# Expert sums built turned: features on the partitions, 512 tokens moving

### Which function is being tuned?

```python
x = x + 0.5 * _L0_ffn_ref(_layernorm(x), gate_w, w_gate, w_up, w_down, sw_gate, sw_up, sw_down)
x = x + _L0_attn_ref(_layernorm(x), Wq, Wk, Wv, Wo, learnable_bias, softmax_offset)
x = x + 0.5 * _L0_ffn_ref(_layernorm(x), gate_w, w_gate, w_up, w_down, sw_gate, sw_up, sw_down)

# _L0_ffn_ref: E, K, H, I = 64, 6, 256, 176; CAP = 32 tokens per expert
scores = softmax(x @ gate_w.T)
topk_w, topk_i = top_k(scores, K)
g = einsum('ech,ehi->eci', buf, w_gate)      # buf: the tokens of each expert
u = einsum('ech,ehi->eci', buf, w_up)
y = einsum('eci,eih->ech', silu(g) * u, w_down)
out_slots = y[flat_i, slot] * (flat_w * valid)[:, None]
shared = silu(x @ sw_gate) * (x @ sw_up) @ sw_down
return out_slots.reshape(T, K, H).sum(axis=1) + shared
```

### Which lines change?

`combine` and `shared_down` swap their operands. `y` (or the shared down weights) is the stationary operand, 128 features at a time, and `select` (or the shared hidden rows) moves with 512 tokens. A chunk has 8 sum matmuls of 512 columns in place of 16 of 256, and banks 0 to 3 hold two halves of the tokens by two halves of the features, features on partitions. After the last chunk ScalarE and VectorE copy the four banks into `xnT`, 16 transposes turn them back into banks 4 to 7, and VectorE adds those to x. In the first layer the transposes of the following projections move from banks 6 and 7 to 2 and 3, and the first two tiles' projections wait for x before their first product.

```diff
@@ -204,7 +204,7 @@
         if t >= 2:
             take(t - 2)
         act.wait_ge(s.xnT_psum, t + 1)
-        act.copy(m.xnT[:, :, t * P:t * P + P], m.bank[6 + t % 2][:, 0:KC * P].rearrange("p (c n) -> p c n", c=KC))\
+        act.copy(m.xnT[:, :, t * P:t * P + P], m.bank[2 + t % 2][:, 0:KC * P].rearrange("p (c n) -> p c n", c=KC))\
            .then_inc(s.xnT_act, 1)
 
     def take(t):
@@ -240,12 +240,12 @@
         pe.wait_ge(s.xnT_act, t + 1)
         if t >= 2:
             pe.wait_ge(qkv_copied, 2 * (t - 1))
+        else:
+            pe.wait_ge(x_ready, t + 1)
         rows = slice(t * P, t * P + P)
         for c in range(KC):
             pe.matmul(m.bank[4 + t % 2][:, :], m.xnT[:, c, rows], w_qkv[:, c, 0:2 * DM],
                       start=(c == 0), stop=(c == KC - 1))
-        if t < 2:
-            pe.wait_ge(x_ready, t + 1)
         for c in range(KC):
             ins = pe.matmul(m.bank[t % 2][:, 0:DM], m.xnT[:, c, rows], w_qkv[:, c, 2 * DM:3 * DM],
                             start=(c == 0), stop=(c == KC - 1))
@@ -352,9 +352,9 @@
         sh_up_banks = [(bank[4 + 2 * (k % 2)], bank[5 + 2 * (k % 2)]) for k in range(4)] + [(bank[2], bank[3])] * 2
         gu_banks, rows_bank, y_bank = bank[4:6], bank[6], bank[7]
 
-        def sums(t):
-
-            return bank[t // 2][:, t % 2 * DM:t % 2 * DM + DM]
+        def sumsT(half, c):
+
+            return bank[2 * half + c]
 
         out_tiles = w.out.rearrange("b s d -> (b s) d").rearrange("(b t p) d -> b p t d", p=P, t=2)
         x_tiles = w.x.rearrange("(t p) d -> t p d", p=P)
@@ -515,6 +515,9 @@
                 if n == 0:
                     shared_silu(5)
             weigh(NC - 1)
+            for half in range(2):
+                act.wait_ge(sumT_psum, 2 * half + 1)
+                act.copy(m.xnT[:, 0, half * 512:half * 512 + 512], sumsT(half, 0)[:, :]).then_inc(sumT_act, 1)
             if first:
                 project_tiles_scalar(act, m, after, qkv_psum, qkv_copied)
 
@@ -637,10 +640,14 @@
             select_tokens(NC - 1)
             low(NC - 1)
 
+            for half in range(2):
+                vec.wait_ge(sumT_psum, 2 * half + 2)
+                vec.tensor_copy(m.xnT[:, 1, half * 512:half * 512 + 512], sumsT(half, 1)[:, :]).then_inc(sumT_vec, 1)
+
             for b in range(4):
                 vec.wait_ge(sum_psum, b + 1)
                 tiles = m.x[:, 2 * b:2 * b + 2, :].rearrange("p t d -> p (t d)")
-                vec.scalar_tensor_tensor(out=tiles, in0=bank[b][:, :], scalar=0.5, in1=tiles,
+                vec.scalar_tensor_tensor(out=tiles, in0=bank[4 + b][:, :], scalar=0.5, in1=tiles,
                                          op0=ALU.mult, op1=ALU.add).then_inc(x_ready, 1)
                 if first:
                     vec.wait_ge(x_ready, b + 1)
@@ -684,10 +691,10 @@
 
             def shared_down(half):
                 pe.wait_ge(sh_hT_ready, 3 * half + 3)
-                for t in range(4):
+                for c in range(KC):
                     for part in range(3):
-                        ins = pe.matmul(sums(4 * half + t), sh_hT[0:SH[part], part, t * P:t * P + P],
-                                        m.sh_down[0:SH[part], part, :], start=(part == 0 and t % 2 == 0), stop=False,
+                        ins = pe.matmul(sumsT(half, c)[:, :], m.sh_down[0:SH[part], part, c * P:c * P + P],
+                                        sh_hT[0:SH[part], part, :], start=(part == 0), stop=False,
                                         skip_group_check=True)
                 ins.then_inc(sh_y_psum, 1)
 
@@ -750,18 +757,30 @@
                                     slots[slot].hi[:, e * DM:(e + 1) * DM], start=False, stop=True)
                 ins.then_inc(y_psum, 1)
 
-            def combine(n, tiles):
+            def combine(n, halves):
 
                 pe.wait_ge(select_ready, n + 1)
                 pe.wait_ge(y_low_ready, n + 1)
-                for t in tiles:
-                    for part in range(2):
-                        ins = pe.matmul(sums(t), select[:, n % 2, t * P:t * P + P], y[:, n % 2, part, :],
-                                        start=False, stop=(n == NC - 1), skip_group_check=True)
-                    if n == NC - 1 and t % 2 == 1:
+                for half in halves:
+                    for c in range(KC):
+                        for part in range(2):
+                            ins = pe.matmul(sumsT(half, c)[:, :], y[:, n % 2, part, c * P:c * P + P],
+                                            select[:, n % 2, half * 512:half * 512 + 512],
+                                            start=False, stop=(n == NC - 1), skip_group_check=True)
+                        if n == NC - 1:
+                            ins.then_inc(sumT_psum, 1)
+                if halves[-1] == 1 and n < NC - 1:
+                    ins.then_inc(combined, 1)
+
+            def turn_sums(half):
+                pe.wait_ge(sumT_act, half + 1)
+                pe.wait_ge(sumT_vec, half + 1)
+                for t in range(4 * half, 4 * half + 4):
+                    for c in range(KC):
+                        at = t % 2 * DM + c * P
+                        ins = pe.transpose(bank[4 + t // 2][:, at:at + P], m.xnT[:, c, t * P:t * P + P], m.ident[:, :])
+                    if t % 2 == 1:
                         ins.then_inc(sum_psum, 1)
-                if tiles[-1] == NT - 1 and n < NC - 1:
-                    ins.then_inc(combined, 1)
 
             rows_in(0)
             for n in range(NC):
@@ -773,13 +792,15 @@
                 if n == 1:
                     shared_down(1)
                 if n >= 2:
-                    combine(n - 2, range(0, 4))
+                    combine(n - 2, (0,))
                 hidden(n)
                 if n >= 2:
-                    combine(n - 2, range(4, 8))
+                    combine(n - 2, (1,))
                 down(n)
-            combine(NC - 2, range(NT))
-            combine(NC - 1, range(NT))
+            combine(NC - 2, (0, 1))
+            combine(NC - 1, (0, 1))
+            for half in range(2):
+                turn_sums(half)
             if first:
                 project_tiles_tensor(pe, m, after, attention_loaded, x_ready, qkv_psum, qkv_copied)
```

More of the change, by code:

```diff
@@ L232, in turn @@
         for c in range(KC):
-            ins = pe.transpose(m.bank[6 + t % 2][:, c * P:c * P + P], m.xn[:, t, c * P:c * P + P], m.ident[:, :])
+            ins = pe.transpose(m.bank[2 + t % 2][:, c * P:c * P + P], m.xn[:, t, c * P:c * P + P], m.ident[:, :])
         ins.then_inc(s.xnT_psum, 1)
@@ L332, in feed_forward @@
          xgT_psum, xgT_ready, gu_psum, silu_ready, h_ready, hT_psum, hT_ready,
-         y_psum, y_high_ready, y_low_ready, select_ready, combined, sum_psum,
+         y_psum, y_high_ready, y_low_ready, select_ready, combined, sumT_psum, sumT_vec, sumT_act, sum_psum,
          x_ready, out_stored, place_ready, weight_index_ready,
@@ L341, in feed_forward @@
              "xgT_psum xgT_ready gu_psum silu_ready h_ready hT_psum hT_ready "
-             "y_psum y_high_ready y_low_ready select_ready combined sum_psum "
+             "y_psum y_high_ready y_low_ready select_ready combined sumT_psum sumT_vec sumT_act sum_psum "
              "x_ready out_stored place_ready weight_index_ready "
```

### Where does the old version spend its time?

The page is one execution under the profiler, slowest core; times in us unless marked ns, Lnnn a source line. Parts: engine busy times, 40 slices in busy tenths (PEclk is TensorE's granted clock), DMA queues, the critical chain, the costliest instruction groups (busy, mean ns, idle before and its releaser), DMA issues. The chain is left out here.

```text
span 499.5 us, 10893 instructions
## 1 busy us (share of the span) xinstructions
PE 436.2 (87%) x3456; PEld 276.2 (55%) x3456; DVE 300.0 (60%) x1135; ACT 222.7 (45%) x590; POOL 149.8 (30%) x402
## 2 busy tenths in 40 slices
PE   3998899999979739898988888887779979999996
PEld 1745366666555426555555556554563527565655
DVE  6283234434364857989998999995818422444443
ACT  6220101111135358989998989895533010111110
POOL 2002343434000652444545353520000332444400
PEclk9999899999999956999999999999969999999999
DMA  8999389999790029614006000000051616999952
GB/s 254 360 378 361 114 300 385 357 337 344 224 139 2 0 87 369 242 28 59 0 0 86 1 0 1 0 1 1 0 206 53 225 40 249 361 349 346 347 190 84
DMA packets 27628, 85.90 MB, mean 172 GB/s; under 512 B 6723, under 2 KB 16580, under 8 KB 23492
## 3 DMA queue, kind: packets, MB, share of 16 engines
q1 hardware_dynamic: 20288, 78.03, 48.4%
q0 software_dynamic: 2560, 4.21, 2.8%
q10 hardware_dynamic: 4740, 3.15, 2.0%
HBM read 80.92 MB, written 4.46 MB: 171 GB/s over the span
## 5 line engine op out<-in xcount | busy, mean ns | idle before, releaser
L1094 PE MATMUL bank<-ident,at_probs 128*128 128x128 f32 x384 | 68.9, 292 | 18.2 <-ACT at_probsT L948 8.3
L436 POOL DMA_INDIRECT ff_xg<-rows,ff_gather_index x32 | 32.1, 1004 | 158.0 <-PE bank L717 69.8
L759 PE MATMUL bank<-ff_y,ff_select 128*128 128x256 f32 x512 | 75.1, 291 | 0.0
L508 ACT ACTIVATE ff_y<-bank,ff_slot_weight 128x256 fp32r<-128x256 f32 x32 | 15.2, 474 | 113.8 <-PE bank L748 113.8
L759 PEld LDWEIGHTS bank<-ff_y,ff_select 128*128 128x128 f32 x512 | 64.7, 190 | 2.2 <-issue 1.1
L1094 PEld LDWEIGHTS bank<-ident,at_probs 128*128 128x128 f32 x384 | 41.2, 144 | 41.3 <-ACT at_probs L959 15.0
L959 ACT ACTIVATE at_probs<-scratch,at_neg_max 128x256 f32<-128x256 f32 x128 | 63.5, 496 | 0.0
L1024 DVE CUSTOM_DVE_ANT_0 scratch<-bank,spare,at_neg_offset 128x256 f32<-128x256 f32 x128 | 61.5, 480 | 0.0
L957 ACT ACTIVATE at_probs<-scratch,at_neg_max 128x128 f32<-128x128 f32 x128 | 50.3, 393 | 15.7 <-DVE at_neg_max L1024 15.3
L615 DVE TENSOR_TENSOR ff_h<-bank,ff_gsilu 128x176 f32<-128x176 f32 x32 | 10.9, 342 | 69.9 <-ACT ff_gsilu L500 69.9
L1022 DVE CUSTOM_DVE_ANT_0 scratch<-bank,spare,at_neg_offset 128x128 f32<-128x128 f32 x128 | 44.6, 348 | 11.8 <-issue 9.6
(11 more groups left out here) (132 smaller groups left out, 706.6 us busy)
## 6 DMA issues: line engine op xcount, KB each, us to landing
w_gu<-in_w_gu SPq DMA_DIRECT2D x24, 1408.0 KB, 13.8
w_lo<-in_w_lo SPq DMA_DIRECT2D x24, 512.0 KB, 14.6
spare<-in_w_gu SPq DMA_DIRECT2D x4, 1408.0 KB, 11.3
scratch<-in_w_gu SPq DMA_DIRECT2D x4, 1408.0 KB, 10.7
w_hi<-in_w_hi SPq DMA_DIRECT2D x24, 192.0 KB, 16.6
spare<-bias_rows_dram SPq DMA_DIRECT2D x32, 128.0 KB, 5.2
rows<-xn ACTq DMA_DIRECT2D x2, 1024.0 KB, 19.8
spare<-in_w_lo SPq DMA_DIRECT2D x4, 512.0 KB, 12.5
```

What stands on the lines that cost most here:

```text
L436: pool.indirect_dma_start(out=xg[:, n % AHEAD, :], out_offset=None, in_=w.rows, in_offset=bass.IndirectOffsetOnAxis(ap=gather_index[:, n:n ...
L759: ins = pe.matmul(sums(t), select[:, n % 2, t * P:t * P + P], y[:, n % 2, part, :], start=False, stop=(n == NC - 1), skip_group_check=True)
L1094: ins = pe.transpose(probs_banks[a][:, j * P:j * P + P], probs[:, (2 * p + a) % 8, j * P:j * P + P], m.ident[:, :])
```

### How long did it take before?

| | |
|---|---|
| time, median of 3 runs | 499.6 us (496.66 to 500.44) |
| time of the profiled execution | 501.27 us |
| its span | 499.5 us |
| TensorE matmul (PE) busy | 436.2 us, 87% |
| VectorE (DVE) busy | 300.0 us, 60% |
| ScalarE (ACT) busy | 222.7 us, 45% |
| GpSimd (POOL) busy | 149.8 us, 30% |
| L759 PE, the sums: matmuls, busy | 512, 75.1 us |
| L728 PE, gate and up | 384, 35.2 us |
| L643 DVE adds to x, in the last layer | 4, 2.48 us |
| granted TensorE clock, 80 to 140 us | 1.00 |

### Faster or slower?

Run time went up by 0.73%.

The changed kernel takes 503.28 us (median of 12 runs, 500.73 to 506.3), the kernel before 500.08 us (12 runs, 496.66 to 502.71). The ratio is 1.0073, with a 95% interval of 1.0038 to 1.0109: slower by 1.9 to 5.5 us. Ratios go by executions in the chip's usual, fast state; one slow execution, 503.82 us of the turned sums without the way back, is left out of its ratio.

The account below looks back on a forecast made before the run. The prediction took TensorE to limit the expert loop. From 499.6 us it subtracted 6.6 for shorter sums in two layers and added 4.0 for later adds, giving 497.0; it predicted 497.2 us, 8 times in 10 between 493.5 and 501.5.

Parts of the forecast that it names:

- the price of a start: Expert loop's sum matmuls: each start costs about 0.02 us beyond its columns, and turning removes eight starts per chunk.
- the second group: Later sum matmuls of a chunk, 102.82 to 103.97 us: about 0.2 us shorter, about 3 us per layer over fourteen chunks.
- run of sums that closes a layer: The closing 32 sums after the loop, 4.10 us before: another 0.3 us saved per layer.
- The first group is free: Earlier sums of a chunk: shortening them becomes waiting for VectorE's copy of the next rows, gaining 0.05 us at most.
- The end of a layer: After the last chunk's sums begin: first add at 2.7 us instead of 0.7, 2.0 later per layer, 4.0 in all.
- Weights in time: Weight transfers for the expert loop: they land before they are needed, with no time added.
- The other side: Whole kernel, slower side: 512 columns cost twice 256 (0.254 us), loop gains nothing, tails stay: 503.6 us; no separate chance.

### Why was the prediction wrong?

**The cause of the measured outcome.** The way back after the last chunk is the loss, and the loop gave almost nothing to pay for it. With the way back (copies, 16 transposes, adds from other banks) put on the old sums the kernel took 503.39 us against 499.47 (ratio 1.0099, 1.0062 to 1.0135); with the turned sums and no way back it took 498.83 (ratio 0.9996, 0.9968 to 1.0025). By the two traces of the change itself, the loop gives 0.4 us per layer and the way to the first add costs 1.83 us per layer. Two layers make 2 x (1.83 - 0.4) = 2.9 us, inside the 1.9 to 5.5 us of the measured ratio, 1.0073 (1.0038 to 1.0109).

**The step that failed: the price of a start.** The forecast gave the loop 6.6 us in two layers; it gave 0.8 by the traces. The forecast rested on eight weight loads in 1.01 us, 0.127 us per sum matmul: it set 0.107 us for the columns against it and took the other 0.02 us for a cost of each start, eight of which would be saved per chunk. The single records say otherwise. Within a group of the loop, matmuls of 256 columns start 0.120 us apart and those of 512 columns 0.233 to 0.236: halving the number of starts saves about 0.005 us for each pair. What made the mean high is in part a price per group: the first distance of a group is 0.08 us longer (0.200 against 0.120, and 0.317 against 0.234), and so is the step from the last sum to the next product (0.209, and 0.316). Both groups are still there after the change and pay it as before. So the second group, forecast to become 0.2 us shorter, became 0.02 us shorter (from 1.15 to 1.13 us), and a chunk 0.03 us.

In the uninterrupted run of sums that closes a layer a start does cost more: 512 columns settle at 0.227 us there, against 0.240 for two of 256, 0.013 us per pair, and the 256 further columns take 0.107 us, as forecast. That run became 0.18 us shorter (4.10 to 3.92), where 0.3 was forecast. Why the loop's groups of four do not reach 0.227 us is not shown.

The forecast was also larger than its own prices allow. A group loses four starts, 0.08 us at 0.02 each, or 8 x 0.127 - 4 x 0.22 = 0.14 us by its two matmul times, and not 0.2. Over fourteen chunks that is 1.1 to 1.9 us per layer in place of about 3.

The Trainium skill (TensorE: Matmul & The Clock Gate, Back-to-back issue gap) prices an isolated matmul of N columns at N/2.4 + 2.5 ns, thus 109 ns for 256 and 216 ns for 512, and says that in a stream of loads and matmuls this is too much for large N: 131 ns for 512 columns. The trace does not bear out the second figure. Here such pairs of 512 columns start 227 to 236 ns apart, and the measurement decides; doubling the columns nearly doubles the time, as by the first rule (0.234 over 0.120, a factor of 1.95), and the measured distances lie 5 to 10% above that rule's figures.

**The first group is free: right, but it did not matter.** Of a chunk's two groups of sums, the prediction said that shortening the first only turns into waiting for VectorE's copy of the next rows. With half of the first group left out, TensorE waited 0.55 us there and the kernel took 499.38 us against 499.47. In the change the first group did not get shorter at all: 1.09 us from its first load to the turn of the hidden rows, in both kernels.

**The end of a layer: right.** The first add of the sums to x was forecast 2.0 us later per layer, by waiting for all the sums of the last chunk and for VectorE's second copy, which stands ahead of the adds. It came 1.83 us later (8.37 against 6.54 us after the last gate-and-up product). In the changed kernel VectorE's second copy starts at 494.56 and takes 0.69 us, and the first add follows at 495.17; the last of the first bank's four transposes ends at 495.12, so taking away one of the two alone would bring little. That was read from the trace, not tried.

**Weights in time: wrong, though it cost nothing here.** The prediction said that weights land before they are needed, and counted on it in a loop 3 us shorter. In the profiled layer 1 the last chunk's weights land at 134.30 us in the kernel before and at 133.59 in the changed one. SyncE issues the bias transfers right behind, and these lines show it, in the kernel before

```profile
134.39 5.75 SPq L134 DMA_DIRECT2D spare<-bias_rows_dram  x11
```

and in the changed one

```profile
133.69 6.42 SPq L134 DMA_DIRECT2D spare<-bias_rows_dram  x13
```

The last chunk's first product starts at 135.47 us before and at 133.75 after: about 1.1 us to spare before, 0.1 after (where a product did wait for its weights, it started 0.06 us behind their landing). With half of the second group left out chunks were 4.69 us apart in place of 5.06, then waited up to 2.3 us for weights, and the kernel took 496.92 us against 499.47, about a quarter of what the shorter chunks would have given. In layer 1 nothing of it was left. So even with a start as dear as was thought, layer 1 could have given about a microsecond in these traces; in layer 2, where they land 2.3 us before their use, the shorter chunks kept 3.0 of 4.8 us.

**The other side.** The prediction's own case for slower (a 512-column matmul costs twice one of 256, the later adds stay) gave 503.6 us; 503.28 was measured. Its mechanism is nearly the one found, but the close number is in part luck: it put the loop at nothing (0.8 us by the traces), the end at 4.0 us (3.7), and started from 499.6 us (500.08). The evidence for choosing between the two cases stood in the trace: single starts within a group, in place of a mean over the group with its edges.

**What stays open.** The stretch from the first add to the last projection of layer 1 is 28.48 us before and 29.65 after, with 3.4 and 6.8 us of half clock in it. With the turned sums alone and with the way back alone it is 29.6 us, with 6.8 us of half clock too. With half of the first group left out it is 28.7 us with 3.4 us of half clock, with half of the second group left out 27.0 us with none. So this stretch follows the clock. All four traced kernels that have some part of the change show 6.8 us of half clock there, and none of the three without it; with one trace of each, whether the change brings it about is not shown. If it does, it adds 1.2 us to the 2.9 above, and the measured interval holds both sums.

The clock of whole executions may be a part of it, but not the whole. Four of the changed kernel's twelve had a mean granted clock of 0.951 and took 505.38 to 506.3 us; of the 39 executions of the kernel before that ran beside the experiments none lay under 0.954. Yet the six of the changed kernel at 0.959 or more took 500.73 to 502.57 us, where those of the kernel before took 496.25 to 501.92.

### What carries over to other kernels?

Read the price of a start from the distances of single starts inside a run of like instructions, never from a group's mean: a group's edges (here 0.17 us in all) look like a cost per instruction, and fusing instructions won't save them. Swapping operands to double the moving columns gained next to nothing on these full 128 x 128 matmuls (0.005 us per pair in short groups, 0.013 in a long run), so a fixed cost at the end of the layer, here 1.8 us of copies and transposes before the first add, decides the sign. And before pricing a faster loop, find when the last of its transfers lands: in the trace here about one microsecond was all that could be had in the first layer.

### What did the runs show of the hardware?

- Matmuls of 128 x 128 weights with fp32r operands start 0.120 us apart with 256 moving columns, whichever operand moves, and with 512 columns 0.231 to 0.236 apart in a group of four and 0.227 once a run of sixteen has settled, at a granted clock of 1.00 (2.4 GHz). Every matmul has its own weight load, 190 ns long on average, which overlaps the matmuls before it.
- The first distance in a group of such sums is about 0.08 us longer than the rest, and the step from the last sum to the f32 down products 0.08 to 0.09 us, in groups of four and of eight.
- The slowest executions were those with the lowest granted clock, but not in strict order: of the 12 of the changed kernel the six at 0.951 to 0.956 took 504.0 to 506.3 us, the four at 0.959 to 0.961 took 500.73 to 502.57 and the two at 0.966 took 501.93 and 501.97.
- Where the gate-and-up products waited for their weights, their first load started 0.06 us after the last transfer had landed (119.98 and 120.04 us, 126.78 and 126.84, with half of the second group left out).
